# Attention scores from two full-height products and one half-height product, with K's and Q's parts copied onto both partition halves

**Profile.** How to read it: one execution, slowest core, us unless ns; L and a number is a source line. 1 busy time by engine, 2 the same in 40 slices (tenths; PEclk the granted TensorE clock), 3 DMA queues, 4 the chain that set the end, 5 groups by cost and what they waited for, 6 DMA issues and landing times.

```text
span 1442.6 us, 27326 instructions
## 1 busy us (share of the span) xinstructions
PE 1299.1 (90%) x8200; PEld 925.1 (64%) x8200; DVE 994.0 (69%) x3227; ACT 729.1 (51%) x1923; POOL 592.2 (41%) x846
## 2 busy tenths in 40 slices
PE   5798999899899899899999989986799999999990
PEld 4455676576576576576567656563588888888870
DVE  5698678767767767867867876768655555555554
ACT  2466656656646656656665664746322222222224
POOL 0235425425424524633542542412444544454434
PEclk9699999999999999999999999997899999999995
DMA  8000000000001001000000000066467767767757
GB/s 251 16 8 9 30 31 16 31 31 15 30 13 33 31 1 45 2 29 30 16 30 31 16 2 31 1 219 191 99 147 151 148 150 148 148 150 150 148 116 240
DMA packets 75756, 107.67 MB, mean 75 GB/s; under 512 B 12801, under 2 KB 40961, under 8 KB 75489
## 3 DMA queue, kind: packets, MB, share of 16 engines
q1 hardware_dynamic: 61984, 87.25, 21.5%
q0 software_dynamic: 13632, 18.69, 7.7%
HBM read 83.87 MB, written 22.05 MB: 73 GB/s over the span
## 4 chain that ended last, share of the span: by engine, by line
PE 66%; DVE 15%; ACT 9%; issue 6%; DMA 2%; POOL 0%; SPq 0%; DVEq 0%; ACTq 0%; POOLq 0%
PE PS L773 13%; PE PS L676 10%; PE PS L795 9%; PE PS L660 7%; PE PS L587 6%; ACT arena L867 5%; PE PS L650 4%; DVE arena L1122 4%; PE PS L513 3%; ACT w2H L843 2%; PE PS L576 2%; PE PS L787 2%; PE PS L539 2%; DVE w1H L1131 1%; PE PS L505 1%
## 5 line engine op out<-in xcount | busy, mean ns | idle before, releaser
L1541 POOL TENSOR_SCALAR arena<-arena 128x512 f32<-128x512 f32 (+3 forms) x512 | 276.8, 545 | 422.3 <-DVE arena L1127 419.3
L867 ACT ACTIVATE arena<-arena 128x512 f32<-128x512 f32 (+3 forms) x512 | 285.6, 559 | 172.9 <-DVE arena L1122 169.0
L1122 DVE CUSTOM_DVE_ANT_0 arena<-PS,cst 128x512 f32<-128x512 f32 (+3 forms) x512 | 243.9, 477 | 10.4 <-PE PS L650 10.1
L660 PE MATMUL PS<-cst,arena 128*128 128x128 f32 x1280 | 227.1, 290 | 19.2 <-ACT arena L891 9.0
L660 PEld LDWEIGHTS PS<-cst,arena 128*128 128x128 f32 x1280 | 143.3, 144 | 101.8 <-issue 48.3
L650 PE MATMUL PS<-w2H 64*128 64x512 f32 (+3 forms) x1536 | 191.4, 355 | 15.6 <-DVE arena L1122 13.5
L1573 POOL DMA_INDIRECT sum_rows<-arena,scatter_l x71 | 112.5, 1585 | 182.9 <-DVE arena L1446 168.5
L991 ACT ACTIVATE hT<-PS 128x512 f32<-128x512 f32 x71 | 42.5, 599 | 275.7 <-PE PS L787 275.7
L650 PEld LDWEIGHTS PS<-w2H 64*128 64x128 f32 x1536 | 116.9, 189 | 82.1 <-DVE arena L1122 52.4
L676 PE MATMUL PS<-arena 128*64 128x512 f32 (+3 forms) x1024 | 157.0, 448 | 10.1 <-DVE w2H L1033 7.6
L891 ACT ACTIVATE arena<-PS 128x512 f32<-128x512 f32 (+3 forms) x256 | 110.2, 431 | 109.7 <-PE PS L660 109.6
(11 more groups left out here) (174 smaller groups left out, 2240.4 us busy)
## 6 DMA issues: line engine op xcount, KB each, us to landing
arena<-in_b SPq DMA_DIRECT2D x142, 256.0 KB, 4.4
arena<-in_xT SPq DMA_DIRECT2D x8, 512.0 KB, 4.0
arena<-in_cT SPq DMA_DIRECT2D x8, 512.0 KB, 5.0
arena<-in_x SPq DMA_DIRECT2D x8, 512.0 KB, 3.9
x_rows<-arena SPq DMA_DIRECT2D x8, 512.0 KB, 3.6
sum_rows<-arena SPq DMA_DIRECT2D x8, 512.0 KB, 4.7
arena<-in_W1T SPq DMA_DIRECT2D x1, 4096.0 KB, 24.6
arena<-in_W3T SPq DMA_DIRECT2D x1, 4096.0 KB, 16.5
```

Source lines behind the costliest of these rows:

```text
L660: last = nc.tensor.transpose(PS[:, 4 + e, j * P:(j + 1) * P], prob[:, u % BUFS, j * P:(j + 1) * P], ident)
L867: A(prob[:, b, 0:n], prob[:, b, 0:n], ACT.Exp, bias=smin[:, b:b + 1], scale=-1.0, accum_out=ssum[:, b:b + 1]).then_inc(a_e, 1)
L1122: V.tensor_tensor_reduce(prob[:, b, 0:n], PS[:, score_bank(r, u), 0:n], cst[:, C_MASK + SEQ - n:C_MASK + SEQ], 1.0, 3.0 * FAR, ALU.add, AL ...
L1541: G.tensor_scalar(prob[:, b, 0:n], prob[:, b, 0:n], sinv[:, b:b + 1], 1.0, ALU.mult, ALU.mult).then_inc(g_n, 1)
```

**Timings so far.**

- time, median of 3 runs: 1440.4 us (1438.93 to 1442.35)
- profiled execution: 1444.4 us, its span 1442.6 us
- granted TensorE clock, mean: 0.962
- TensorE busy (matmul): 1299.1 us, 90%
- VectorE, ScalarE, GpSimd busy: 994.0, 729.1, 592.2 us
- the chain that ended last: PE 66%, DVE 15%, ACT 9%, issue 6%, DMA 2%
- rounds: about 118 us each; attention ends near 1,016 us

**Computes.**

```python
q = einsum('bpm,hmd->bphd', fp8_round(x), fp8_round(W_Q)) + b_Q
k = einsum('bpm,hmd->bphd', fp8_round(ctx), fp8_round(W_K)) + b_K
v = einsum('bpm,hmd->bphd', fp8_round(ctx), fp8_round(W_V)) + b_V
scores = einsum('bqhd,bkhd->bhqk', q, k) / 8
scores = where(causal, scores, -1000.)
z = einsum('bkhd,bhqk->bqhd', v, softmax(scores))
out = einsum('bqhd,hdm->bqm', z, W_O) + b_O
```

**Modification.** QH·KH and QH·KL are summed in one product over all 128 rows. For that, K2 holds KH of one head in one half of the partitions and KL of it in the other, Q2 holds QH of one head in both halves, and these are filled by eight DMAs of 64 partitions for each pair of heads, which SyncE issues. The first scores of a pair wait for them. KH, QH and KL have one buffer in place of two, so ScalarE and VectorE wait for the copies of the projection before. SyncE's list is now ordered by units.

```diff
-        QH, QL, KH, KL = (w2H[:, n * 2 * SEQ:(n + 1) * 2 * SEQ]... for n in range(4))
+        K2, Q2 = (w2H[:, n * 4 * SEQ:(n + 1) * 4 * SEQ].rearrange("p (a e b) -> p a e b", a=2, e=2) for n in range(2))
...
+            def stack(r, job, k):
+                event = at(r.i, 2 * PAIRS, kq_events(job, k))
+                lower, upper = slice(0, HD), slice(HD, P)
+                sp.wait_ge(a_h, event)
+                if job == "K":
+                    sp.dma_start(K2[lower, k % 2, 0, :].bitcast(F32), KH[lower].bitcast(F32)).then_inc(s_k2, 16)
+                    sp.dma_start(K2[upper, k % 2, 1, :].bitcast(F32), KH[upper].bitcast(F32)).then_inc(s_k2, 16)
+                    sp.wait_ge(d_l, event)
+                    sp.dma_start(K2[upper, k % 2, 0, :].bitcast(F32), KL[lower].bitcast(F32)).then_inc(s_k2, 16)
+                    sp.dma_start(K2[lower, k % 2, 1, :].bitcast(F32), KL[upper].bitcast(F32)).then_inc(s_k2, 16)
+                else:
+                    for e, own in enumerate((lower, upper)):
+                        sp.dma_start(Q2[lower, k % 2, e, :].bitcast(F32), QH[own].bitcast(F32)).then_inc(s_q2, 16)
+                        sp.dma_start(Q2[upper, k % 2, e, :].bitcast(F32), QH[own].bitcast(F32)).then_inc(s_q2, 16)
...
+            def run(r):
+                for u in range(UNITS):
+                    for job, k in r.slot(u):
+                        if job in ("K", "Q"):
+                            stack(r, job, k)
+                    if r.tail and u == 16:
+                        store_x2(r.i - 1)
+                    if r.ahead and u == 31:
+                        sp.wait_ge(g_res2, at(r.i, 1, 1))
+                        load_rows(r.i + 1)
...
                 if u % (2 * TT) == 0:
                     pe.wait_ge(d_l, at(r.i, 2 * PAIRS, 2 * p + 2))
+                    pe.wait_ge(s_k2, 64 * at(r.i, PAIRS, p + 1))
+                    pe.wait_ge(s_q2, 64 * at(r.i, PAIRS, p + 1))
                 wait_past(pe, d_min, r.i, UNITS, u - 1)
                 banks = [PS[:, score_bank(r, u + e), :] for e in range(2)]
-                for n_part, (q_part, k_part) in enumerate(((QH, KH), (QH, KL), (QL, KH))):
-                    for e in range(2):
-                        half = slice(e * HD, (e + 1) * HD)
-                        last = mm(banks[e][:, 0:n], q_part[half, p % 2, t * P:(t + 1) * P], k_part[half, p % 2, 0:n],
-                           start=n_part == 0, stop=n_part == 2)
-                        if n_part == 2:
-                            last.then_inc(p_s, 1)
+                for e in range(2):
+                    mm(banks[e][:, 0:n], Q2[:, p % 2, e, t * P:(t + 1) * P], K2[:, p % 2, e, 0:n], start=True, stop=False)
+                for e in range(2):
+                    half = slice(e * HD, (e + 1) * HD)
+                    mm(banks[e][:, 0:n], QL[p % 2][half, t * P:(t + 1) * P], K2[half, p % 2, e, 0:n], start=False, stop=True)\
+                        .then_inc(p_s, 1)
...
                     high, bias = (KH, bK_c) if job == "K" else (QH, nbQ)
-                    act.wait_ge(p_kq, at(r.i, 2 * PAIRS, kq_events(job, k)))
-                    A(high[:, k % 2, :], B6, ACT.Identity, bias=bias[:, k:k + 1]).then_inc(a_h, 1)
+                    event = at(r.i, 2 * PAIRS, kq_events(job, k))
+                    if event > 2:
+                        act.wait_ge(d_l, event - 2)
+                        act.wait_ge(s_k2 if job == "K" else s_q2, 64 * (kq_count(r, k) - 1))
+                    act.wait_ge(p_kq, event)
+                    A(high, B6, ACT.Identity, bias=bias[:, k:k + 1]).then_inc(a_h, 1)
...
+                    if job == "K" and kq_count(r, k) > 1:
+                        ve.wait_ge(s_k2, 64 * (kq_count(r, k) - 1))
+                    V.scalar_tensor_tensor(low, B6, bias[:, k:k + 1], high.bitcast(F32), ALU.add, ALU.subtract).then_inc(d_l, 1)
```

More of the change, by code:

```diff
@@ L141, in kq_events, with kq_count @@
     return 2 * k + (1 if job == "K" else 2) + (2 * PAIRS if k < 2 else 0)
+def kq_count(r, k):
+    return at(r.i, PAIRS, k + 1 + (PAIRS if k < 2 else 0))
 def prologue():
@@ L216, in decoder_kernel @@
         ZH, ZL = (w1H[:, n * PAIRS * SEQ:(n + 1) * PAIRS * SEQ].rearrange("p (a b) -> p a b", b=SEQ) for n in range(2))
-        QH, QL, KH, KL = (w2H[:, n * 2 * SEQ:(n + 1) * 2 * SEQ].rearrange("p (a b) -> p a b", b=SEQ) for n in range(4))
+        K2, Q2 = (w2H[:, n * 4 * SEQ:(n + 1) * 4 * SEQ].rearrange("p (a e b) -> p a e b", a=2, e=2) for n in range(2))
         wOH, wOL = (w2H[:, 8 * SEQ + n * PAIRS * DIM:8 * SEQ + (n + 1) * PAIRS * DIM].rearrange("p (a b) -> p a b", b=DIM)
@@ L220, in decoder_kernel @@
         hT = sb("hT", [P, FF])
-        ARENA = 32 * 1024 + 520
+        KL = hT[:, :].bitcast(F32R)
+        ARENA = 32 * 1024 + 1178
         with nc.sbuf_tensor("arena", [P, ARENA], F32) as arena:
@@ L226, in decoder_kernel @@
         xgTH, xgTL = (sb(name, [P, 2, DIM], F32R) for name in ("xgTH", "xgTL"))
+        QL = [part[:, :, :].rearrange("p a b -> p (a b)") for part in (xgTH, xgTL)]
         sb("arena_rest", [P, ARENA - 2 * NE * DC * FF - 4 * DIM])
@@ L257, in decoder_kernel @@
         bd_s, m_s = view(0, DC, P), view(0, DC, DIM)
-        cq_s, x1qT_s = view(0, DC, SEQ, dt=BF16), view(0, DC, SEQ, dt=BF16)
+        cq_s = view(0, DC, SEQ, dt=BF16)
         EARLY = used[0]
+        q_s = view(0, DC, SEQ)
+        assert used[0] == 2 * NE * DC * FF
+        view(0, 2, SEQ)
+        x1qT_s = view(0, DC, SEQ, dt=BF16)
         x1q_s = view(0, TT, DIM, dt=FP8)
@@ L264, in decoder_kernel @@
         bO_b = view(0, DIM)
-        q_s = view(0, DC, SEQ)
         x2T_s = q_s
@@ L274, in decoder_kernel @@
         wO_raw = w2H_raw[:, 8 * SEQ + PAIRS * DIM:8 * SEQ + 2 * PAIRS * DIM].rearrange("p (a b) -> p a b", b=DIM)
-        magic_s = view(0, DC, SEQ)
+        magic_s = qm_s
+        KH, QH = view(0, SEQ, dt=F32R), view(0, SEQ, dt=F32R)
         kv_flat = kv_s.rearrange("p a b -> p (a b)").rearrange("p (a k b) -> p a k b", a=2, k=DC)
@@ L340, in decoder_kernel @@
         p_kq, a_h, d_l = sem("KQ_mm"), sem("KQ_rounded"), sem("KQ_rest")
+        s_k2, s_q2 = sem("K_stacked"), sem("Q_stacked")
         p_s, p_t, p_z = sem("score_mm"), sem("probT_mm"), sem("z_mm")
@@ new lines, in run @@
+            def run(r):
[8 more added lines that the diff above has]
+                        load_rows(r.i + 1)
+            for job, k in (("K", 0), ("Q", 0), ("K", 1), ("Q", 1)):
+                stack(prologue(), job, k)
@@ L433, in _ @@
             sp.wait_ge(g_cq, 1)
             load_transposed(1)
[L435 to L444, removed]
+            run(first_round())
+            for i in range(1, NB - 1):
+                sp.wait_ge(g_cq, i + 1)
+                load_transposed(i + 1)
+                run(middle_round(i))
@@ L447, in _ @@
+            run(last_round())
             wait_read(sp, last_round().number("V", PAIRS - 1))
@@ L1030, in read @@
                 if job in ("K", "Q"):
-                    high, low, bias = (KH, KL, bK_c) if job == "K" else (QH, QL, nbQ)
+                    high, low, bias = (KH, KL, bK_c) if job == "K" else (QH, QL[k % 2], nbQ)
                     ve.wait_ge(a_h, at(r.i, 2 * PAIRS, kq_events(job, k)))
-                    V.scalar_tensor_tensor(low[:, k % 2, :], B6, bias[:, k:k + 1], high[:, k % 2, :].bitcast(F32),
-                                           ALU.add, ALU.subtract).then_inc(d_l, 1)
+                    if job == "K" and kq_count(r, k) > 1:
+                        ve.wait_ge(s_k2, 64 * (kq_count(r, k) - 1))
+                    V.scalar_tensor_tensor(low, B6, bias[:, k:k + 1], high.bitcast(F32), ALU.add, ALU.subtract).then_inc(d_l, 1)
                     return
@@ L1073, in context_magic @@
                 wait_past(ve, g_cq, r.i, 1, 1)
+                if r.i == 0:
+                    ve.wait_ge(s_wcvt, len(WEIGHT_PARTS))
                 V.tensor_scalar(qm_s.bitcast(U32), cT_s.bitcast(U32), 0x7F800000, None, ALU.bitwise_and).then_inc(d_ce, 1)
@@ L1191, in round_weights @@
                     wait_past(ve, s_wcvt, j, 1, 0)
+                    if j == 2:
+                        ve.wait_ge(g_cq, 1)
                     V.tensor_scalar(magic.bitcast(U32), raw.bitcast(U32), 0x7F800000, None, ALU.bitwise_and).then_inc(s_wexp, 1)
```

**Forecast.** The prediction took TensorE to bound the attention rounds, busy some 111 of every 118 us. It summed 1440 - 10 (weight loads) + 20 (16 stall, 4 prologue) = 1450 us, range 1430 to 1476.

**Effect.** Slower: a run takes 2.9% more time than it did.

| | before | after |
|---|---|---|
| time, median of 5 runs | 1440.39 us (1438.93 to 1442.35) | 1482.84 us (1479.22 to 1490.41) |
| ratio to before | | 1.0293 (95%: 1.027 to 1.0317) |
| profiled execution, its span | 1444.4, 1442.6 us | 1490.41, 1488.5 us |
| granted clock, mean | 0.962 | 0.953 |
| first, last score product starts at | 41.65, 947.87 us | 44.74, 994.00 us |

The kernel became 42 us slower, 2.9%. The profiled execution is the slowest of the five, so its span overstates the typical loss by some us. Up to the first scores 3.1 us are added, between the first and the last 43.0 us, and behind them nothing.

The account below looks back on a forecast made before the run.

Parts of the forecast that it names:

- The sign and the mechanism: Whole kernel: slower, chance 0.60, because Q's copies outlast the 3.9 us of slack before a pair's first scores.
- two terms of its sum: In the attention rounds: 10 us gained by fewer weight loads, and 16 us of stall for Q's copies.
- The six half-height products already cost three streams, and afterwards it is three again.: Score products: two heads' products run side by side; afterwards two full-height streams and one side-by-side pair, so no stream is saved.
- Two weight loads fewer gain 10 us.: Score products: two weight loads saved per call, 0.1 us at 128 columns, 0.15 us for each of 64 pairs, 10 us.
- Four copies issued 0.5 us apart, the fourth lands near 4 us, and TensorE stands 0.25 us before each of 64 pairs, 16 us in all.: Between QH and a pair's first scores: four 128 KB DMAs outlast 3.9 us of slack, adding 16 us of stall.
- 4 us more in the prologue.: Prologue, before the attention rounds: nothing hides the copies there, which adds 4 us.

**Why the prediction was wrong.**

It forecast 1450 us (1430 to 1476), slower with 0.60. The sign and the mechanism were right: Q's copies do not fit in the room between QH and its pair's first scores, and TensorE stands. The time, 1482.84 us against 1440.39, lies outside the range, since two terms of its sum were mis-sized, both too kind.

- **The six half-height products already cost three streams, and afterwards it is three again.** Held. In the trace before, the two heads' half-height products start 0.003 us apart, and the three pairs of a 512-column block follow each other at 0.33 and 0.23 us; after, the two full-height products start 0.31 us apart and the last pair 0.33 us later, side by side. The Trainium skill, TensorE: Matmul & The Clock Gate, section "Part 3: Packing small matmuls — row/col tiling", says that matmuls on distinct row groups run concurrently, about 4 ns apart in their starts; by that page too there were no three streams to be saved, and this trace agrees with 3 ns.
- **Two weight loads fewer gain 10 us.** This step failed. With the full-height form and no copy at all, the kernel took 1449.31 us against 1442.28 us, a ratio of 1.0038 (1.0019 to 1.0057): a loss of about 6 us. A block of 128 columns takes 0.63 us from its first start to the next instruction where it took 0.48. At 512 columns the starts follow each other at 0.31 and 0.33 us and the next instruction 0.43 us behind the last pair, where it was 0.33, 0.23 and 0.32. Some of it is given back ahead of the block. Why the last pair takes longer behind full-height products stays open.
- **Four copies issued 0.5 us apart, the fourth lands near 4 us, and TensorE stands 0.25 us before each of 64 pairs, 16 us in all.** This step failed, and it is the main one: the stall was put at half of what it is. Summed over the 64 pairs of heads, the gap before the first scores (from the start of the matmul before them to their own start) grew from 11.9 to 47.2 us. The first pair belongs to the prologue; without it the gaps grew from 9.6 to 41.3 us, 32 us or 0.5 us a pair. Three small things were missed in the undisturbed chain. The fourth issue starts 1.81 us behind QH (Q as ScalarE has rounded it), where 1.5 was counted, as the issues are 0.6 us apart. It lands 2.4 us after it starts, as forecast, so at 4.2 us, but the product starts another 0.25 us later, at 4.45. And the room was taken as 3.9 us, up to the start of the scores in one place, where in 35 of the 64 pairs the matmul before starts 3.6 to 3.8 us behind QH and the scores could have started 0.03 us later (the median gap of the new form without copies). These 35 all wait, with a gap of 0.93 us in the median.
- **A transfer of instructions in the chain.** The forecast did not look for this, and it is the other part of the same miss. In 20 of the last 62 pairs a 16 KB transfer of the instruction queue overlaps the chain from QH to the last landing, and the last copy then lands after 5.05 us in the median in place of 4.21, and TensorE stands up to 2.1 us. These 20 pairs hold 20.9 of the 41.3 us. That the instruction transfers delay the copies is read from this coincidence, which the traces with two copies and with half-size copies repeat; no run took them away.
- **4 us more in the prologue.** Held: the first scores start 3.1 us later.

The main cause of the measured loss is this wait of TensorE for Q's copies at the first scores of a pair, in 38 of 64 pairs. Three runs show it. With the copies and waits kept but six half-height products again the kernel still took 1482.52 us. With all copies gone and the new form kept it took 1449.31 us: the copies and what waits for them are worth 33 us, and the form alone 6 to 7 (beside the copies the ratios are 1.0293 with it and 1.0294 without). And with two of Q's four copies taken away, 1.3 us of issuing, it took 1456.75 us, 26 us less. That it is a matter of time in the chain, of issues and of landing both, is shown by four copies of half the size: the same bytes as two whole ones, 1471.07 us. The 67 MB of copies as a load on the buffers are no cause that the traces show: the costliest instructions of ScalarE and VectorE last as long as before, 559 and 477 ns. Nor are ScalarE's new waits for the copies: it is idle for 5.9 us ahead of its rounding, where it was 5.7.

The Trainium skill, DMA: Bandwidth & Descriptors, section "Anatomy of one DMA — SWDGE (gpsimd) path", puts a DMA's fixed part at about 2.0 us on GpSimd's path. The copies here are issued by SyncE, and the sizes measured point the same way, to a landing that is mostly fixed: halved from 128 to 64 KB, a copy lands 2.08 us after its issue starts where it took 2.37.

A way out that did not work: with the Q projection one unit earlier the kernel took 1497.43 us. TensorE's wait for copies fell from 37.2 to 19.6 us, but Q's projection then waited 34.9 us for VectorE to read K's out of the same PSUM bank.

**What to carry to other kernels.**

When a copy is put between a producer and an engine that was never short of it, add up the whole chain: the issues one behind the other up to the start of the last, then its landing, then the step from the landing to the waiting instruction. Compare it with the room at the place where the consumer is earliest, up to the start of the instruction before, and look in the trace for transfers, those of instructions too, that can fall into the chain. Before counting products that fall away, see in the starts of single matmuls whether they ran side by side. And a product moved earlier to make room needs its bank free that much earlier too.

**What the runs showed of the hardware.**

- A DMA of 64 partitions by 2 KB, from buffer to buffer, keeps SyncE's queue for 0.60 us if another goes ahead of it (0.46 for the first of a row); one of 64 partitions by 1 KB just as long. Counted from the start of its issue, it lands after 2.4 and 2.1 us, and the waiting matmul starts 0.25 us later.
- 29 of the 512 issues of copies in the kernel after took over 0.65 us, up to 2.12 us. All of them overlap a transfer that the profile calls instruction, 25 a 16 KB one and four only an 8 KB one; 16 shorter issues overlap a 16 KB one too.
- A block of matmuls cannot be sized by its own length. The block with full-height products first lasts 0.15 to 0.28 us longer than the one of half-height products, but the median gap ahead of it shrinks from 0.15 to 0.03 us at 512 columns and from 0.31 to 0.03 at 256. Between the matmuls before and behind, the median of a 256-column block is 0.86 us in both.
